# A gated-delta layer with quantized FFN on one core: a new order for the prologue and the first two bodies

## The chip, the cores and the metric

The kernel runs on one NeuronCore of a Trainium2 chip. The metric is the time of one execution in microseconds, and every time below is in microseconds unless it says ns. A chip run of this kernel gives a time, and one execution is also recorded by the hardware profiler.

## What is computed

The input is a hidden state of 16 batches, 256 steps and 128 channels. The reference, cut to what matters:

```python
xn = layernorm(x)
ctrl = xn @ W_ctrl + b_ctrl        # update, angle, cand, q, k, v, alpha, beta, out gate
q, k, v = (heads(silu(conv4(t))) for t in (q_in, k_in, v_in))   # 16 heads of 8
q, k = q / |q|, k / |k|
for t in range(256):               # two recurrences, step after step
    vec = upd * rot(vec @ W_block, angle) + (1 - upd) * silu(cand)
    delta = v - S^T k
    S = alpha * S + beta * outer(k, delta)
    read = S^T q
s = (concat(rms(reads), rms(vecs)) @ W_out + b_out) * sigmoid(out_gate)
g = silu(fp4_linear(silu(fp4_linear(xn, gate)) * fp4_linear(xn, up), down))
out = x + s * g
```

Both recurrences are serial in time. The matrix recurrence on S is folded into pairs of two steps: with two keys, two values and their coefficients at hand, a pair makes one update of S. The FFN quantizes its inputs in blocks of 16.

## The kernel before, in words

The 256 steps are cut into 8 chunks of 32 steps, numbered 0 to 7. A chunk is prepared (layer norm, projections, evacuations, a turn of the layout from channels on partitions to batch and head on partitions), then VectorE walks through its 16 pairs, and afterwards its reads, its FFN and its output are finished. The engines run the chunks in a pipeline: while VectorE is in the body of chunk c, the other engines prepare chunk c + 2 and finish chunks c - 1 and c - 2. All order is written out by hand: each engine has a list before the loop (`before`), a list for each body (`body`, with its own branch for chunk 0) and a list behind it, and every list is worked off in order. Semaphores join the lists. The main counters are `pj_done` (projections done by TensorE), `pj_evac` (projections evacuated by ScalarE, eight to a chunk), `f_evac` (rotations evacuated), `prepb` (steps of the pair preparation, 15 to a chunk) and `st_ready` (square roots of the key and query norms).

**TensorE** projects into two banks, PJ0 and PJ1, in turn (`project`, L1539; `turn`, L1519, waits until the bank is evacuated). The order of a chunk's projections is TURNS (L1528): queries, keys, angles, values, candidates, update gate, alpha/beta, then two rotations of 512 columns (`rotate`, L1554). Queries, keys and values are convolutions of four taps, so that each takes four times the matmuls of the others. The taps' weights are made at the start by spreading a row over 128 partitions in three banks (L1698) and multiplying by the weights on VectorE (L1361). `sumsq` (L1576) sums squares of queries and keys for the norms, `transpose_xq` (L1562) and `gate_up` (L1602) serve the FFN.

**The layout turn.** From chunk 1 on a tile is stored to a scratch in HBM and loaded in the new layout (L349 to L412). In chunk 0 queries with keys, and later the three vector rows, go directly from SBUF to SBUF by 16 DMAs of one batch each, shared by SyncE and ScalarE (`relay_qk`, L241; `relay_rest`, L248); alpha/beta and values go by HBM.

**GpSimd** scales and rounds the quantizer's inputs (L525, L531, L533, L546, L557), takes the angle remainder (L628), makes the vector rows (L635, L642), normalizes and combines keys and queries of the next chunk (`prepb_norm`, L274, and `prepb_pair`, L298) and multiplies out the reads (L566). For chunk 0 VectorE makes the pair preparation and the products of the rotations itself (L1398 to L1402).

**VectorE** runs `pair_step` (L1302). A pair multiplies keys by the state (L1315), reduces (L1320), takes the difference (L1324), makes the outer product (L1327), decays (L1337) and adds (L1345). Between these it makes two steps of the vector recurrence, each a product (L1278) and a reduction (L1285). Between difference and outer product stands `fill`, a side job for that pair: in the first body (`first_fill`, L1404) the input scales x_scale (L1139), the layer norm statistics (L1120), the angle rounding (L1187), the inversions of norms (L1130, L1171), the product of gate and up (L1166) and the scales of the FFN's hidden tile. A body begins with the copy of eight pairs of keys into PSUM (`load_keys`, L1300), and body 0 waits before this for the relayed vector rows (L1489) and for the whole preparation (L1490).

Of the kernel before, what the change touches and what calls it, by code (L numbers as in the profile page):

```python
# [5 lines left out]
NB, NT, D = 16, 256, 128  # L6
# [22 lines left out]
RELAY = 16 * NB  # L29

def build(nc, hidden, wcols, bcols, conv_rows, conv_cols, wblk, wffn_gate, wffn_up, wffn_down,
# [5 lines left out]
    with ExitStack() as ctx:  # L38
# [101 lines left out]
        VV = T_B[:, 400:400 + NG]  # L140
        SS = GATE_B[:, F:F + 4 * CT]
# [17 lines left out]
        names = ("ln_stats ln_aggr ln_std ln_rstd xn_ready pj_done pj_evac f_evac n_ready f_ready sc_ready "  # L159
# [73 lines left out]
        def relaid(semaphores, c):  # L233

            first = 0 if semaphores is lb_v or c % 2 else RELAY - 16
            return semaphores[c % 2], first + 16 * (c // 2 + 1)

        def taken(c, semaphores, stored):
            return (semaphores[0], RELAY) if c == 0 else (stored, 16 * c)

        def relay_qk(eng, b0, b1):  # L241

            eng.wait_ge(s["pj_evac"], 3)
            for b in range(b0, b1):
                eng.dma_start(LB[0][b * HH:(b + 1) * HH, :, 0:2, :].rearrange("q l n t -> q l (n t)"),
                              ZQ[:, b].rearrange("c n t -> c (n t)")).then_inc(lb_qk[0], 16)

        def relay_rest(eng, b0, b1):  # L248

            eng.wait_ge(s["f_evac"], 2)  # L250
            eng.wait_ge(s["rc_done"], 1)
            for b in range(b0, b1):
                eng.dma_start(LB[0][b * HH:(b + 1) * HH, :, 3:6, :].rearrange("q l n t -> q l (n t)"),
                              ZR[:, b].rearrange("c n t -> c (n t)")).then_inc(lb_in[0], 16)
# [74 lines left out]

        @block.sync  # L330
        def _(sp):
# [17 lines left out]
            def store_qk(ch):  # L349
                (k, p), c = ch, num(ch)  # L350
                sp.wait_ge(s["pj_evac"], 8 * c + 3)
# [4 lines left out]

            def load_qk(ch):
                (k, p), c = ch, num(ch)
                sp.wait_ge(zqk_st, 16 * c)
# [5 lines left out]
            def store_v(ch):  # L365
                (k, p), c = ch, num(ch)
                sp.wait_ge(s["pj_evac"], 8 * c + 5)
# [11 lines left out]
            def store_rest(ch):  # L379
# [3 lines left out]
                sp.wait_ge(s["rotated"], c)  # L383
# [5 lines left out]
            def load_rest(ch):  # L389
                (k, p), c = ch, num(ch)  # L390
                sp.wait_ge(z_st, 16 * c)
# [5 lines left out]
            def store_ab(ch):  # L397

                (k, p), c = ch, num(ch)
                sp.wait_ge(s["pj_evac"], 8 * c + 8)  # L400
# [43 lines left out]
            def before():  # L444
# [21 lines left out]
                load_x((1, 0))  # L466
# [53 lines left out]
        def _(pool):  # L520
# [109 lines left out]
            def ret_cand(ch):  # L630
                (k, p), c = ch, num(ch)
                pool.wait_ge(s["pj_evac"], 8 * c + 7)
                if past(c):
                    pool.wait_ge(*taken(c - 1, lb_in, z_st))
# [3 lines left out]
            def rotations(ch):  # L638
                c = num(ch)
                pool.wait_ge(s["pj_evac"], 8 * c + 7)  # L640
# [22 lines left out]
            def before():  # L663
# [10 lines left out]
                for buffer, free in ((SM, out_st), (V2, s["sm"]), (XR[:, :, :].rearrange("q g d -> q (g d)"), s["out_ready"])):  # L674
# [4 lines left out]

                pool.wait_ge(cvd, 4)  # L680
                g.tensor_tensor(wq_h[:, :].rearrange("q (n b) -> q n b", b=QB), wq_src[:, :].rearrange("q (n b) -> q n b", b=QB),
                                bcast(wq_s[:, 3, :], 2, QB), MUL).then_inc(cact, 1)
                angle_rest((0, 0))
# [4 lines left out]
                ret_cand((0, 0))  # L688
                pool.wait_ge(cact, 3)
                g.tensor_tensor(wq_src[:, :].rearrange("q (n b) -> q n b", b=QB), wq_h[:, :].rearrange("q (n b) -> q n b", b=QB),  # L690
                                bcast(wq_s[:, 1, :], 2, QB), MUL).then_inc(cact, 1)

            def body(ch, c):
                nxt, nxt2, prv, prv2 = move(ch, 1), move(ch, 2), move(ch, -1), move(ch, -2)
                if c == 0:
                    x_scaled(ch)
                    angle_rest(nxt)
                    x_round(ch)
                    ret_cand(nxt)
                    rotations(nxt)  # L700
                    x_scaled(nxt)
                    prepb_norm(pool, g.tensor_tensor, nxt)
                    x_round(nxt)
                    prepb_pair(pool, g.tensor_tensor, nxt)
                    angle_rest(nxt2)
                    h_scaled(ch)
                    h_round(ch)
# [41 lines left out]
        def _(act):  # L749
# [6 lines left out]
            def store_ab():  # L756
                act.wait_ge(s["pj_evac"], 8)
# [39 lines left out]
            def copy_xnt(ch):  # L797
                (k, p), c = ch, num(ch)
                act.wait_ge(s["pj_done"], 10 * c + 1)
                src = PJ[0][:, :].rearrange("q (b t) -> q b t", t=CT)  # L800
                if past(c):
                    act.wait_ge(s["pj_done"], 10 * (c - 1) + 8)
# [6 lines left out]
            def evac_qkv(ch, n, first=False):  # L809
                c = num(ch)  # L810
                act.wait_ge(s["pj_done"], 10 * c + (2, 3, 5)[n])
                if past(c):
                    if n == 2:
                        act.wait_ge(zv_st, 16 * c)
                    else:
                        act.wait_ge(*taken(c - 1, lb_qk, zqk_st))
                src = PJ[(1 + n) % 2 if n < 2 else 0][:, :].rearrange("q (b t) -> q b t", t=CT)
# [8 lines left out]
            def evac_cand(ch):  # L826
                c = num(ch)
                act.wait_ge(s["pj_done"], 10 * c + 6)
                if past(c):
                    act.wait_ge(s["rc_done"], c)  # L830
                a.activation(CAND[:, :], PJ[1][:, :], ACT.Silu, bias=b_all[:, 2:3]).then_inc(s["pj_evac"], 1)  # L831

            def evac_ang(ch):
                c = num(ch)
                act.wait_ge(s["pj_done"], 10 * c + 4)
# [4 lines left out]
                a.activation(YA[:, :], PJ[1][:, :], ACT.Identity, bias=ang_bias[:, :], scale=1.0 / TWO_PI)\  # L840
# [9 lines left out]
            def evac_gates(ch):  # L850
                (k, p), c = ch, num(ch)
                act.wait_ge(s["pj_done"], 10 * c + 7)
                if past(2 * c):
                    act.wait_ge(s["f_evac"], 2 * c)
                if past(c - 1):
                    act.wait_ge(s["rotated"], c - 1)
                if past(c):
                    act.wait_ge(s["rc_done"], c)
                a.activation(UPD[:, :], PJ[0][:, :], ACT.Sigmoid, bias=b_all[:, 0:1])  # L859
                a.activation(RET[:, :], PJ[0][:, :], ACT.Sigmoid, bias=neg_bug[:, :], scale=-1.0).then_inc(s["pj_evac"], 1)  # L860
                act.wait_ge(s["pj_done"], 10 * c + 8)
                if past(16 * c):
                    act.wait_ge(ab_st, 16 * c)
                a.activation(AB[:, :], PJ[1][0:32, :], ACT.Sigmoid, bias=b_all[0:32, 6:7]).then_inc(s["pj_evac"], 1)  # L864
# [15 lines left out]

            def norms_sqrt(ch):
# [6 lines left out]
            def evac_rotations(ch):  # L888

                c = num(ch)  # L890
                act.wait_ge(*taken(c - 1, lb_in, z_st))
                for f in range(2):
                    act.wait_ge(s["pj_done"], 10 * c + 9 + f)
# [954 lines left out]
```

## Time and profile before

| what | value |
|---|---|
| runs: lowest, median, highest | 531.17, 532.57, 533.19 |
| profiled execution | 532.92 |
| its span | 531.1 |
| busy VectorE (DVE) | 463.9 (87%) |
| busy TensorE (PE) | 378.3 (71%) |
| busy GpSimd (POOL) | 362.6 (68%) |
| busy ScalarE (ACT) | 229.8 (43%) |

The span runs from the first to the last instruction. A share of busy time is a mean over stages of different kinds, so the time has to be read by stage: the prologue, in which nothing overlaps with a recurrence, the first two bodies, in which the pipeline fills, and the rest.

### The profile page before, as it was taken

What the parts mean: (1) busy time and instruction counts of PE and PEld (TensorE: products, weight loads), DVE (VectorE), ACT (ScalarE), POOL (GpSimd) and SP (SyncE); (2) the same over time, 40 slices, a digit from 0 to 9 for tenths busy, and PEclk for the clock granted to TensorE, in tenths of its full rate; (3) what the DMA queues carried; (4) which work ended last, traced back from release to release, by engine and by line L of the source; (5) the groups of instructions that cost most, each with busy time, mean ns of one, the idle gap of its engine ahead of it and who ended that gap; (6) DMA issues with size and microseconds to landing.
All of it is one profiled execution on the core that took longest, in us unless ns stands there. A gap on an engine that the chain in (4) does not pass through costs nothing.

```text
span 531.1 us, 6001 instructions
## 1 busy us (share of the span) xinstructions
PE 378.3 (71%) x1311; PEld 226.6 (43%) x1311; DVE 463.9 (87%) x1756; ACT 229.8 (43%) x420; POOL 362.6 (68%) x284
## 2 busy tenths in 40 slices
PE   6969659458683797578867885789868385585625
PEld 2333244135233453435363643554555163264514
DVE  4846678935999999999999999999999999999972
ACT  2354653456236534555345434653364225133321
POOL 2350065639968975799658976888698959923951
PEclk9998869868986799769965898579858655566665
DMA  4154328102640545037411752064405410301233
GB/s 128 39 95 71 68 59 184 23 4 65 157 81 1 128 119 106 14 86 183 99 20 34 165 141 49 0 151 129 89 0 133 116 20 0 99 1 21 60 79 79
DMA packets 152106, 41.14 MB, mean 77 GB/s; under 512 B 135236, under 2 KB 150020, under 8 KB 152071
## 3 DMA queue, kind: packets, MB, share of 16 engines
q1 hardware_dynamic: 149326, 39.92, 32.9%
q10 hardware_dynamic: 2744, 0.85, 0.9%
q8 instruction: 10, 0.16, 0.1%
q14 instruction: 26, 0.20, 0.1%
HBM read 21.36 MB, written 18.09 MB: 74 GB/s over the span
## 4 chain that ended last, share of the span: by engine, by line
DVE 57%; PE 14%; POOL 12%; ACT 7%; issue 6%; DMA 2%; SPq 1%; ACTq 1%; DVEq 0%; POOLq 0%
DVE MP L1315 7%; DVE R L1206 6%; DVE S L1337 6%; DVE D_B L1320 6%; DVE D_B L1327 5%; DVE VP L1278 4%; DVE D_B L1285 3%; POOL PQ L566 3%; PE PJ L1547 3%; DVE S L1345 3%; DVE D_B L1139 2%; PE PJ L1559 2%; DVE ln_sd L1132 2%; DVE HID L1166 2%; PE GATE_B L1585 1%
## 5 line engine op out<-in xcount | busy, mean ns | idle before, releaser
L1547 PE MATMUL PJ<-XC,w_tap 128*128 128x512 f32 x192 | 92.6, 629 | 4.5 <-ACT XC L804 4.1
L566 POOL TENSOR_TENSOR PQ<-S,Q 128x2048 f32<-128x2048 f32 (+4 forms) x25 | 73.4, 2969 | 3.5 <-DVE S L1345 3.4
L1547 PEld LDWEIGHTS PJ<-XC,w_tap 128*128 128x128 f32 x192 | 38.3, 202 | 50.2 <-issue 43.6
L1337 DVE SCALAR_TENSOR_TENSOR S<-S,GA,D_B 128x64 f32<-128x64 f32 x256 | 59.2, 273 | 0.0
L1278 DVE TENSOR_TENSOR VP<-LB,D_B 128x48 f32<-128x48 f32 x256 | 57.9, 226 | 0.0
L1315 DVE TENSOR_TENSOR MP<-S,K_B 128x256 f32<-128x256 f32 x128 | 53.6, 419 | 4.1
L1327 DVE TENSOR_TENSOR D_B<-K_B,DT 128x256 f32<-128x256 f32 x128 | 54.0, 422 | 1.0
L1320 DVE TENSOR_REDUCE D_B<-MP 128x32 f32<-128x256 f32 x128 | 53.5, 418 | 0.0
L1285 DVE TENSOR_REDUCE D_B<-VP 128x16 f32<-128x48 f32 x256 | 51.7, 202 | 0.0
L1559 PE MATMUL PJ<-YA,w_rot 128*128 128x512 f32 x32 | 27.7, 1018 | 31.2 <-ACT RET L860 29.6
L1614 PE MATMUL UP_B<-w_gu,XQT 128*128 128x352 f32 x64 | 29.8, 552 | 26.5 <-DVE HID L1166 23.5
L1585 PE MATMUL GATE_B<-SQ,ident 128*128 128x128 f32 x128 | 28.3, 410 | 27.5 <-ACT SQ L878 27.5
L525 POOL TENSOR_TENSOR HID<-HID,h_s 128x1408 f32<-128x1408 f32 x8 | 20.7, 2588 | 38.3 <-DVE h_s L1145 38.3
L1206 DVE TENSOR_REDUCE R<-PQ 128x256 f32<-128x2048 f32 (+5 forms) x18 | 38.7, 2151 | 7.9 <-POOL PQ L566 6.0
L531 POOL TENSOR_TENSOR HID<-HM,HID 128x1408 f32<-128x1408 f32 x8 | 25.3, 3159 | 22.7 <-ACT HM L785 22.7
L1585 PEld LDWEIGHTS GATE_B<-SQ,ident 128*128 128x128 f32 x128 | 26.1, 311 | 29.9 <-ACT SQ L878 29.9
L1345 DVE TENSOR_TENSOR S<-S,D_B 128x128 f32<-128x128 f32 x128 | 36.7, 286 | 0.0
L908 ACT ACTIVATE SG<-GATE_B 128x352 f32<-128x352 f32 x32 | 14.8, 461 | 44.1 <-PE UP_B L1614 43.9
L1550 PE MATMUL PJ<-XC,w_all 128*128 128x512 f32 (+1 forms) x64 | 32.5, 604 | 0.6 <-ACT ZV L824 0.6
L1632 PE MATMUL T_B<-ident,HID 128*128 128x128 f32 (+1 forms) x96 | 20.9, 338 | 16.4 <-ACT HQT L916 10.8
L1609 PE MATMUL GATE_B<-w_gu,XQT 128*128 128x352 f32 x64 | 29.3, 544 | 4.6 <-ACT SG L908 4.1
L1644 PE MATMUL O_B<-w_dn,HQT 128*128 128x128 f32 (+1 forms) x192 | 32.4, 317 | 0.0
(217 smaller groups left out, 930.0 us busy)
## 6 DMA issues: line engine op xcount, KB each, us to landing
z_scratch<-ZR SPq DMA_DIRECT2D x7, 768.0 KB, 4.2
LB<-z_scratch SPq DMA_DIRECT2D x7, 768.0 KB, 5.3
OC<-reads_scratch SPq DMA_DIRECT2D x16, 256.0 KB, 3.0
qk_scratch<-ZQ SPq DMA_DIRECT2D x7, 512.0 KB, 3.3
LB<-qk_scratch SPq DMA_DIRECT2D x7, 512.0 KB, 4.1
v_scratch<-ZV SPq DMA_DIRECT2D x8, 256.0 KB, 3.1
LB<-v_scratch SPq DMA_DIRECT2D x8, 256.0 KB, 3.4
reads_scratch<-VH SPq DMA_DIRECT2D x8, 256.0 KB, 2.6
```

Source lines behind the costliest of these rows:

```text
L566: g.tensor_tensor(PQ[x][:, m0:m1, :, 0:HD].rearrange("q m (h j) i -> q (m h) j i", j=HD), S[:, slot:slot + n].rearrange("q m h j i -> q (m ...
L1206: ins = v.tensor_reduce(R[:, x, m0:m1, :].rearrange("q m l -> q (m l)"), PQ[x][:, m0:m1, :, :].rearrange("q m l i -> q (m l) i"), AX.X, ADD)
L1278: v.tensor_tensor(VP[:, :, :].rearrange("q (g e) f -> q g e f", e=2), LB[p][:, :, 3:6, t].rearrange("q (g e) f -> q g e f", e=2), bcast(VR ...
L1285: v.tensor_reduce(VR[:, slot, :, 0:2], VP[:, :, :].rearrange("q (g e) f -> q g e f", e=2), AX.X, ADD)\
L1315: v.tensor_tensor(MP[:, :, :, :, :], bcast(S[:, slot], 1, 2), bcast(keys[:, 0:2, :].rearrange("q x (h i) -> q x h i", i=HD), 3, HD), MUL). ...
L1320: v.tensor_reduce(PD.rearrange("q l x -> q x l"), MP[:, :, :, :, :].rearrange("q x h j i -> q x (h j) i"), AX.X, ADD).then_inc(s["pred"], 1)
L1327: v.tensor_tensor(OP.rearrange("q x (h j i) -> q x h j i", j=HD, i=HD), bcast(keys[:, 2:4, :].rearrange("q x (h i) -> q x h i", i=HD), 3, HD),
L1337: ins = v.scalar_tensor_tensor(S[:, new, hl].rearrange("q j i -> q (j i)"), S[:, slot, hl].rearrange("q j i -> q (j i)"), GA[p][:, hl, m:m ...
L1345: v.tensor_tensor(S[:, new].rearrange("q h j i -> q (h j i)"), S[:, new].rearrange("q h j i -> q (h j i)"), OP[:, 1], ADD).then_inc(s["sta ...
L1547: ins = mm(o, w_tap[:, TAP_OF[u], j, :], XC[:, :, j:j + CT], start=(j == 0), stop=(j == TAPS - 1))
L1559: mm(PJ[f][:, :], w_rot[:, f].rearrange("q g e -> q (g e)"), YA[:, :], start=True, stop=True)\
L1585: ins = mm(SS.rearrange("q (h t) -> q h t", h=2), ident[:, :], SQ[:, :, :].rearrange("q (h i) t -> q h i t", i=HD)[:, :, i, :], start=(i = ...
```

## The change

TensorE projects chunk 0 in another order: keys, alpha/beta, values, angles, update gate, candidates, the rotations, and queries last; it spreads the keys' and values' taps ahead of everything and the queries' taps later. Only the keys of chunk 0 are relayed inside SBUF (12 DMAs by SyncE, 4 by ScalarE); queries and vector rows go by HBM. The norms of chunk 0 are made for keys (`k0_*`) and queries apart, the pair preparation is split into `prep_keys` on VectorE and `prep_queries` on GpSimd, and body 0 begins after `prep_keys`. Its vector recurrence starts at pair 6 (LAG), with three steps to a pair and one more in pairs 6 and 7. The products of the rotations of chunk 0 go to GpSimd. The side jobs of body 0 and the lists of the engines for the first two chunks stand in a new order. The diff, cut to its core:

```diff
+DONE0 = {"xnt": 1, "k": 2, "ab": 3, "v": 4, "ang": 5, "gates": 6, "cand": 7, "rot": 8, "q": 10}
+EVAC0 = {"xnt": 1, "k": 2, "ab": 3, "v": 4, "ang": 5, "cand": 6, "gates": 7, "q": 8}
+LAG = 6
+KEYS_SP = 12
...
# SyncE, before
-                relay_qk(sp, 0, 11)
+                relay_keys(sp, 0, KEYS_SP)
                 store_v((0, 0))
                 load_v((0, 0))
-                relay_rest(sp, 0, 10)
+                store_rest((0, 0))
+                store_queries()
+                load_x((1, 0))
+                load_rest((0, 0))
+                load_queries()
...
# GpSimd, body 0
-                    x_scaled(ch)
+                    x_scaled(nxt)
                     angle_rest(nxt)
-                    x_round(ch)
+                    x_round(nxt)
+                    prep_queries(pool, g.tensor_tensor)
                     ret_cand(nxt)
                     rotations(nxt)
-                    x_scaled(nxt)
                     prepb_norm(pool, g.tensor_tensor, nxt)
-                    x_round(nxt)
+                    h_scaled(ch)
                     prepb_pair(pool, g.tensor_tensor, nxt)
+                    h_round(ch)
                     angle_rest(nxt2)
-                    h_scaled(ch)
-                    h_round(ch)
                     ret_cand(nxt2)
                     rotations(nxt2)
...
# ScalarE, before, the new list from the first projection on
+                x_offset((0, 0))
+                evac_qkv((0, 0), 1, first=True)
+                evac_ab((0, 0))
+                store_ab()
+                relay_keys(act, KEYS_SP, NB)
+                evac_qkv((0, 0), 2, first=True)
+                load_ab()
+                evac_ang((0, 0))
+                a.activation(warm[:, :], eps[:, 0:1], ACT.Sqrt)
+                squares_keys()
+                norms_sqrt_half(1, s["k0_st"], s["k0_ss"])
+                ln_sqrt((0, 1))
+                sine((0, 0))
+                evac_cand((0, 0))
+                evac_gates((0, 0))
+                ln_normal((0, 1))
+                evac_rotations((0, 0))
+                evac_qkv((0, 0), 0, first=True)
+                copy_xnt((0, 1))
...
+                out_gate((0, 0))
+                copy_xqt((0, 0))
+                evac_qkv((0, 1), 0)
# ScalarE, body 0, the new list
+                    evac_qkv(nxt, 1)
+                    evac_ang(nxt)
+                    x_offset(nxt)
+                    silu_gate(ch, 0)
+                    evac_qkv(nxt, 2)
+                    silu_gate(ch, 1)
+                    evac_cand(nxt)
+                    silu_gate(ch, 2)
+                    sine(nxt)
+                    silu_gate(ch, 3)
+                    squares_queries()
+                    norms_sqrt_half(0, s["st_ready"], s["ss_ready"])
+                    ln_sqrt(nxt2)
+                    evac_gates(nxt)
+                    evac_ab(nxt)
+                    evac_rotations(nxt)
+                    squares(nxt)
+                    ln_normal(nxt2)
+                    norms_sqrt(nxt)
+                    copy_xnt(nxt2)
+                    copy_xqt(nxt)
+                    h_offset(ch)
...
# VectorE, the side jobs of body 0
+                if m == 1: x_scale(nxt)
+                elif m == 3: angle_round(nxt)
+                elif m == 5: ln_stats(nxt2); ln_aggregate(nxt2)
+                elif m == 8: inv_norms_half(0, s["st_ready"], s["ri_ready"]); ln_inverse(nxt2)
+                elif m == 9: query_dots(); h_scale(ch)
+                elif m == 10: inv_norms(nxt)
+                elif m == 12: pair_dots(nxt); angle_round(nxt2)
+                elif m == 13: ln_stats(nxt3); ln_aggregate(nxt3)
+                elif m == 15: ln_inverse(nxt3)
+                if m in (4, 6, 7, 8): h_mul(ch, (4, 6, 7, 8).index(m))
...
# TensorE, before, from the queries of chunk 0 on, and body 0
+                project((0, 0), 9, -1)
                 transpose_xn((0, 1))
...
+                out_gate((0, 0))
+                pe.wait_ge(wt_ev, 3)
+                transpose_xq((0, 0))
+                project((0, 1), *TURNS[0])
...
+                    project(nxt, *TURNS[1])
+                    project(nxt, *TURNS[2])
+                    gate_up(ch, 0)
+                    project(nxt, *TURNS[3])
+                    gate_up(ch, 1)
+                    project(nxt, *TURNS[4])
+                    gate_up(ch, 2)
                     project(nxt, *TURNS[5])
+                    gate_up(ch, 3)
+                    sumsq_half(0, s["sq_ready"], s["ss_ready"])
                     project(nxt, *TURNS[6])
                     rotate(nxt)
+                    sumsq(nxt)
                     transpose_xn(nxt2)
...
                     transpose_xq(nxt)
+                    for u, col in TURNS:
+                        project(nxt2, u, col)
                     rotate(nxt2)
                     out_gate(nxt)
                     sumsq(nxt2)
```

## Rows read from the trace of the kernel before

**Rows 1.** The timeline of VectorE, the copies of keys that begin bodies 0 and 1.

```profile
start us, us, engine line op out<-in xcount [idle before <-releaser]
47.68 0.69 DVE L1300 COPY K_B<-KK 128x512 f32<-128x512 f32 x1 [4.29 <-DMA LB<-ZR]
...
114.79 0.68 DVE L1300 COPY K_B<-KK 128x512 f32<-128x512 f32 x1
```

**Rows 2.** The list of waits of VectorE from 47 to 200, longest sum first.

```profile
engine line waited for: us in total, times, longest us
DVE ln_sd L1130 <- ACT ln_sd L768: 11.0, 2, 5.5
DVE R L1206 <- POOL PQ L566: 4.5, 1, 4.5
DVE sr L1171 <- ACT sr L886: 4.4, 1, 4.4
DVE K_B L1300 <- DMA LB<-ZR: 4.3, 1, 4.3
DVE D_B L1139 <- POOL XH L546: 2.5, 1, 2.5
DVE HID L1166 <- ACT SG L908: 1.9, 1, 1.9
```

**Rows 3.** TensorE in eight stretches: third spread, projections, sums, transposes, rotations, sums.

```profile
core 0: us, PE busy (x), PEclk, DMA share, GB/s
7.39:9.10 1.71, 1.71 (x3) 1.00 0.35 100
10.93:17.60 6.67, 6.67 (x9) 1.00 0.22 61
33.09:35.00 1.91, 1.91 (x17) 1.00 0.30 49
34.97:37.70 2.73, 2.73 (x16) 1.00 0.80 153
41.05:46.25 5.20, 5.20 (x9) 0.70 0.66 74
46.25:49.70 3.45, 3.45 (x9) 1.00 0.00 0
61.64:65.08 3.44, 3.44 (x4) 0.57 0.11 19
73.57:77.35 3.78, 3.78 (x17) 0.50 0.10 27
```

**Rows 4.** The timeline of ScalarE in the prologue and at the end of body 0.

```profile
18.13 0.67 ACT L824 ACTIVATE ZQ<-PJ,conv_bias 128x464 f32<-128x464 f32 x1
...
22.19 3.97 ACTq L245 DMA_DIRECT2D LB<-ZQ  x5
...
28.46 1.28 ACT L859 ACT_TABLE_LOAD   x1
29.76 0.69 ACT L859 ACTIVATE UPD<-PJ,b_all 128x512 f32<-128x512 f32 x1
...
31.98 1.06 ACT L878 ACTIVATE SQ<-LB 128x1024 f32<-128x1024 f32 x1 [0.40 <-ACT AB L864]
...
112.78 0.30 ACT L768 ACTIVATE ln_sd<-ln_mv,eps 128x4 f32<-128x4 f32 x1
...
115.75 1.04 ACT L878 ACTIVATE SQ<-LB 128x1024 f32<-128x1024 f32 x1
```

**Rows 5.** The timeline of SyncE's queue, its two sets of relays.

```profile
22.18 7.73 SPq L245 DMA_DIRECT2D LB<-ZQ  x11
...
33.84 7.36 SPq L253 DMA_DIRECT2D LB<-ZR  x10
```

**Rows 6.** The page's DMA issues, with the median time from issue to landing.

```profile
LB<-z_scratch SPq DMA_DIRECT2D x7, 768.0 KB, 5.3
```

**Rows 7.** GpSimd in four stretches: norms; coefficients and angle remainder; scaling; rounding of HID.

```profile
core 0: us, POOL busy (x), PEclk, DMA share, GB/s
82.76:86.74 3.98, 3.90 (x4) 1.00 0.95 254
93.01:100.83 7.82, 7.58 (x13) 1.00 0.22 35
105.34:107.93 2.59, 2.59 (x1) 0.50 0.18 32
115.92:124.95 9.03, 8.87 (x3) 0.63 0.00 1
```

More of the change, by code:

```diff
@@ L233, in relaid, with relay_keys, done, evacuated @@
         def relaid(semaphores, c):
-            first = 0 if semaphores is lb_v or c % 2 else RELAY - 16
+            first = RELAY if semaphores is lb_qk and c % 2 == 0 else 0
             return semaphores[c % 2], first + 16 * (c // 2 + 1)
[L238 to L243, printed above, removed]
+        def relay_keys(eng, b0, b1):
+            eng.wait_ge(s["pj_evac"], EVAC0["k"])
             for b in range(b0, b1):
[L245 to L254, printed above, removed]
+                eng.dma_start(LB[0][b * HH:(b + 1) * HH, :, 1, :], ZQ[:, b, 1, :]).then_inc(lb_qk[0], 16)
+        def done(c, what):
+            return 10 * c + (DONE0 if c == 0 else DONE)[what]
+        def evacuated(c, what):
+            return 8 * c + (EVAC0 if c == 0 else EVAC)[what]
         def even(t, n):
@@ L691, in before @@
                                 bcast(wq_s[:, 1, :], 2, QB), MUL).then_inc(cact, 1)
+                ret_cand((0, 0))
+                rotations((0, 0))
             def body(ch, c):
@@ L1300, in load_keys, with vec_places @@
                 v.tensor_copy(KB, KK[p][:, m:m + KPAIRS, :, :]).then_inc(s["kb"], 1)
+            def vec_places(ch, m):
+                if num(ch):
+                    return {1: (2 * m, 0), 2: (2 * m, 1), 4: (2 * m + 1, 0), 5: (2 * m + 1, 1)}
+                first = 3 * (m - LAG) + min(max(m - LAG, 0), 2)
+                return {n: (first + (n - 1) // 2, (n - 1) % 2) for n in range(1, 7)} if m >= LAG else {}
             def pair_step(ch, m, fill):
@@ L1340, in pair_step @@
                 ins.then_inc(s["decay"], 1)
-                vec_step(ch, t0 + 1, 1)
+                if places.get(5, (0, 0))[1]:
+                    vec_step(ch, *places[5])
+                else:
+                    vec(5)
                 if m == KPAIRS - 1:
@@ L1519, in turn @@
             def turn(c, u):
-                if u < 2:
+                if c == 0:
+                    if u == 9:
+                        pe.wait_ge(s["f_evac"], 1)
+                    elif u > 1:
+                        pe.wait_ge(s["pj_evac"], u - 1 if u < 7 else (EVAC0["gates"], EVAC0["cand"])[u - 7])
+                elif c == 1 and u < 2:
+                    pe.wait_ge(*((s["f_evac"], 2) if u == 0 else (s["pj_evac"], EVAC0["q"])))
+                elif u < 2:
                     if past(2 * c - 1 + u):
@@ L1588, in sumsq, with sumsq_half @@
                 ins.then_inc(s["ss_ready"], 1)
+            def sumsq_half(n, ready, semaphore):
+                pe.wait_ge(ready, 1)
+                if n == 0:
+                    pe.wait_ge(s["sg"], NG)
+                for i in range(HD):
+                    ins = mm(SS.rearrange("q (h t) -> q h t", h=2)[:, :, n * CT:(n + 1) * CT], ident[:, :],
+                             SQ[:, :, n * CT:(n + 1) * CT].rearrange("q (h i) t -> q h i t", i=HD)[:, :, i, :],
+                             start=(i == 0), stop=(i == HD - 1))
+                ins.then_inc(semaphore, 1)
             def reads_meansq(ch):
```

337 lines of the change are left out of this document (198 added, 139 removed).

## The prediction

> **What bounds the kernel now.** I read VectorE's list of waits between the first chunk's recurrence and the third's, then its timeline for the points where a body begins, then the other three engines' timelines and stretches for what it waits for. VectorE loads a chunk's first keys at 47.68 and the next chunk's at 114.79 [rows 1], so the first body lasts 67.11. Its waits sum to 11.0 + 2.5 + 1.9 = 15.4 there, none of them for VectorE's own work: 11.0 is for the layer-norm roots of ScalarE [rows 2]. So the first body has 51.7 of work, 3.23 for each of 16 pairs with its side work. The second body waits 4.4 for the norms of chunk 2 and 4.5 for GpSimd's first product of the reads [rows 2]; after that this list has no wait up to 200. VectorE therefore bounds the kernel from the middle of the second body on, and what the change is worth is how much earlier or later VectorE gets there. In front of the first body it waits 4.3 for the relay of the vector rows [rows 2].
>
> **The earlier start.** The third bank of spread taps, 1.71 [rows 3], no longer stands ahead of the first transposes, so the key projection starts at 10.93 - 1.71 = 9.22. As the first projection it takes 6.67 (the column of the clock reads 1.00 there, yet a later projection takes 3.45; I go by the duration) [rows 3] and ends at 15.9; its evacuation with the three single steps took from 17.60 to 18.80 [rows 3, 4], 1.2, so keys lie ready at 17.1. SyncE issues twelve relays at 0.70 each [rows 5]; the last starts at 24.8. Before, the last one started at 29.2 and the squares, which need all of them, began at 31.98 [rows 4, 5], so landing takes 2.8 at most: 27.6. ScalarE is no faster: from 17.1 it has three table loads of 1.28, four relays of 0.79 (3.97 for five), alpha/beta 0.7, values 1.2, angles 0.7 and two issues with a one-column activation, some 0.9 (an estimate below one relay each): 27.6 too [rows 4]. The squares of the keys are half of 1.06, say 0.6. Their sums are unpriced: 1.91 at the full clock and 3.78 at 0.50 for twice the columns [rows 3], so between 0.95 and 3.78; sixteen weight loads remain, so I take 1.6, nearer the full clock's row. The keys' sums are there at 29.8.
>
> VectorE's path from squares to the end of the preparation took 47.68 - 4.3 - 31.98 = 11.4 [rows 1, 2, 4]. For the keys alone it is shorter, so the first body starts at 39.0 at the latest, 8.7 or more before 47.68, and its first six pairs do not need the vector rows. These come by one store and one load of at most 5.3 each [rows 6], after ScalarE's rotations near 40 and GpSimd's product. SyncE's wait for that store holds the query store, chunk 2's input and both loads behind it; all the same they land by about 55, before the pair that asks for them.
>
> **Where the start goes.** The fourth pair now rounds the angles of chunk 1, and VectorE is in order, so the whole recurrence stands behind that wait. VectorE would get there by 39.0 + 3 x 3.23 = 48.7. The angles come much later. ScalarE, which also stands still for the keys until 27.6, has a root and two small activations (0.6), two table loads (2.56) and four overlapping activations of 512 columns (0.69 each at most, 2.5) between 29.8 and the gates at 35.5 [rows 4]. TensorE then does in order: the rotations of chunk 0, 3.44 since it idled for over 5 before (the row at clock 0.57, the same shape after a pause); the query projection, between 3.45 and 5.20 [rows 3], 4.3 taken as the clock is likely on its way up; four transposes and the output gate, 2.73; thirteen more transposes at the same 0.17 an instruction, 2.2; projections of chunk 1's queries and keys, 6.9; the angles, a quarter of one projection, 0.9 and their evacuation 0.75 [rows 3]. That is 35.5 + 21.2 = 56.7. So VectorE stalls by 8 to 10 at its fourth pair, and the earlier start is gone.
>
> **From there to chunk 1's norms.** Four pairs on, 12.9, the third product of gate and up is made at 69.6. The last up-projection and its SiLU (1.2, estimated for 352 columns from 0.9 and 0.69 for 512) release the query squares at 70.8: 0.6, half sums 2.9 (bounds 0.95 and 3.78; TensorE is mostly idle there, so nearer the slow row), root and small root 0.6, a table load 1.28, gates 1.27: 77.5. Rotations of chunk 1: the row has 3.44 at a clock of 0.57, which makes 1.96 at the full one [rows 3]; bursts stand closer here, and I take the middle, 2.7. Evacuation 0.7, squares 1.06, sums between 1.91 and 3.78, 2.85 taken, root and VectorE's reciprocal 1.35 (an estimate: each below the 1.06 of the squares, with eight times the columns): 86.1. In the kernel before GpSimd starts on these norms at 82.76 [rows 7].
>
> **From the norms to the second body.** GpSimd does before: norms 3.98, the pair coefficients and the angle remainder 7.82 [rows 7]. Its remainder was ready at 100.83 and VectorE began the second body at 114.79: 13.96 of sine, gates, rotations, output gate and the layer-norm root for which the last pair waits [rows 1, 2, 7]. After the change the activation products 2.59 and 9.03 stand in front of that remainder: 3.98 + 2.59 + 7.82 + 9.03 = 23.4, and then 13.4, as a copy of 512 columns (0.6) leaves that stretch of ScalarE. So the second body begins at 86.1 + 36.8 = 122.9, 8.1 late.
>
> The second body gives most back. ScalarE's two activations on HM stood between the layer-norm root at 112.78 and the squares at 115.75 [rows 4]; now they come earlier, which takes 2.97 less the 0.2 of the root, 2.76, off the 4.4 wait. GpSimd's reads product no longer waits behind the activation products, so the 4.5 wait goes too. The sum is 8.1 - 2.76 - 4.5 = **+0.85**.
>
> The remaining edits cost nothing on this path. The lag makes the same 32 vector steps, three or four to a pair from the seventh pair on; VectorE's work stays, and if steps that stand closer wait for one another, the stalls of 8 and more in this body cover it. Without these stalls it would be paid in full. The input scales of chunk 0 and chunk 1's layer norm moved off VectorE into a prologue that waits for keys. The split stores and loads of SyncE all have over 5 of slack.
>
> One price in the trace is worth a check against the notes. The table load took 1.28 and the activation behind it started 0.02 later, at 29.76 [rows 4]. The Trainium skill, "ScalarE: Activation LUTs", section "What ACT_TABLE_LOAD costs", puts a switch at about 2.66, load and a drain; this trace shows no drain. By that rule the five loads up to the gates would cost some 6.9 more, which speaks against a prologue that changes tables so often; the sum goes by the row.
>
> The profiled execution has 532.92 around its span of 531.1; the median shown is 532.57, 0.35 below. So 533.8 for such an execution, **533.4** for the median. A measurement of this kernel can tell about 0.5%, 2.66, from no change, so I forecast no difference that counts.
>
> **Rivals.** First, slower: the relays crawl. The second set of sixteen relays ran from 33.84 until 47.68 [rows 1, 2, 5], 13.8 for pieces of 384 bytes; the keys' pieces are 128 bytes, and if a piece costs the same whatever its size, they land at 17.1 + 13.8 = 30.9 instead of 27.6. ScalarE stands behind them, so all of 3.3 arrives: 536.7. It decides as soon as the landing is over 1.8 late. The first set, with 256 bytes, speaks against it. Chance 0.16. In a sentence by itself: the Trainium skill, "DMA: Bandwidth & Descriptors", section "Why small descriptors are slow (HBM only)", says that transfers inside SBUF do not suffer from small pieces, which would leave 27.6; the 4.3 wait for the second set is against it.
>
> Second, slower by the clock: if TensorE stays at the lower level in each short burst, the query projection costs 0.9 more, the half sums 0.9, the rotations 0.7 and chunk 1's sums 0.9: 536.8. Chance 0.14. The 2.66 table switch would give about 540; chance 0.02.
>
> Third, faster by the clock: all those bursts at the upper level take off 0.65, 1.5, 0.85, 1.95, 0.75 and 0.95, 6.65 in all: 526.7. For it speaks that TensorE's work lies denser now; against it the rows at 0.50 to 0.57 after each pause [rows 3]. Chance 0.18.
>
> Fourth, the start carries through: the angles of chunk 1 come in time, the waits sum to 15.4 as before, and at least 8.7 stays: 523.9 or less. The order of TensorE's list speaks against it. Chance 0.10.
>
> **How the numbers follow.** Same 0.40 for the forecast; slower 0.16 + 0.14 + 0.02 = 0.32; faster 0.28. The range takes in both clock cases and the two slower ones together (540.2), and leaves out most of the fourth and of the table rule: 526.5 to 540.
>
> **What would show it.** Keys loaded for the first body before 39; a wait of 8 or more on the angle rounding in the fourth pair; another before the chunk-2 angles; the second body's keys near 123; no wait for the reads product in it. If the first body shows waits below 20 in all, or the second starts before 115, my chain through TensorE and GpSimd is wrong. If the squares of the keys start after 30, the relays were.

## The result: 1.2% slower, and the profile after

The changed kernel takes 539.66 in the median of four runs (537.90 to 540.58), against 532.80 for the kernel before in its four: a ratio of 1.0119, 95% interval 1.0088 to 1.015. A second set of four, with runs of the kernel before beside it, gave 538.93 and 1.0112 (1.0097 to 1.0127). So it is slower by more than the 0.5% that can be told, where no difference was forecast; the time lies near the upper end of the range.

| what | before | after |
|---|---|---|
| profiled execution | 532.92 | 538.96 |
| its span | 531.1 | 537.1 |
| busy VectorE | 463.9 | 465.6 |
| busy ScalarE | 229.8 | 241.0 |

The timeline of VectorE after: the first copies of keys of bodies 0, 1 and 2, and between them the two roundings of angles.

```profile
37.13 0.69 DVE L1397 COPY K_B<-KK 128x512 f32<-128x512 f32 x1
...
58.87 0.43 DVE L1292 TENSOR_SCALAR YN<-YA 128x512 f32<-128x512 f32 x1 [11.43 <-ACT YA L911]
...
104.56 1.88 DVE L1292 TENSOR_SCALAR YN<-YA 128x512 f32<-128x512 f32 x1 [8.54 <-ACT YA L911]
...
128.64 0.68 DVE L1397 COPY K_B<-KK 128x512 f32<-128x512 f32 x1
...
186.17 0.68 DVE L1397 COPY K_B<-KK 128x512 f32<-128x512 f32 x1
```

Against [rows 1] body 0 begins 47.68 - 37.13 = 10.55 earlier, and body 1 begins 128.64 - 114.79 = 13.85 later. Body 0 lasts 91.5 in place of 67.1. Body 1 gives back: it takes 57.53, and in the kernel before, whose third body began at 180.00, it took 65.21, so 7.68 less. What is left, 6.17, stays nearly constant to the end (6.0 in the span). The list of waits of VectorE from 30 to 200 shows what filled body 0 (of the third line 4.0, and of the last line 1.3, lie outside it):

```profile
engine line waited for: us in total, times, longest us
DVE YN L1292 <- ACT YA L911: 20.0, 2, 11.4
DVE ln_sd L1226 <- ACT ln_sd L837: 11.3, 1, 11.3
DVE sr L1271 <- ACT sr L965: 6.1, 2, 4.0
DVE sr L1267 <- ACT sr L973: 3.4, 2, 2.0
```

The wait for the relayed rows in [rows 2] is gone, and so is the one for the reads product; the first body now waits 20.0 for angles, 11.3 for the layer-norm root in its last pair and 4.1 for roots of norms, 35.4 in all. Without these waits it takes 56.1, where the body before took 51.7. What was late lies on the other engines. ScalarE's timeline between the keys' norms and the gates of chunk 0:

```profile
31.47 0.32 ACT L965 ACTIVATE sr<-GATE_B,eps 128x64 f32<-128x64 f32 x1 [2.90 <-PE GATE_B L1737]
31.68 0.29 ACT L837 ACTIVATE ln_sd<-ln_mv,eps 128x4 f32<-128x4 f32 x1
31.99 1.28 ACT L919 ACT_TABLE_LOAD   x1
33.28 0.63 ACT L919 ACTIVATE YA<-YA 128x512 f32<-128x512 f32 x1
33.93 1.28 ACT L902 ACT_TABLE_LOAD   x1
35.22 0.69 ACT L902 ACTIVATE CAND<-PJ,b_all 128x512 f32<-128x512 f32 x1
35.93 1.28 ACT L930 ACT_TABLE_LOAD   x1
37.22 0.69 ACT L930 ACTIVATE UPD<-PJ,b_all 128x512 f32<-128x512 f32 x1
37.81 0.68 ACT L931 ACTIVATE RET<-PJ,neg_bug 128x512 f32<-128x512 f32 x1
```

Three table loads stand between the root and the gates, not two: sine, candidates and gates each have one. And TensorE's timeline shows that the keys' sums, ready to start when the squares ended at 28.57, waited behind projections of the same list:

```profile
26.02 3.68 PE L1689 MATMUL PJ<-XC,w_all 128*128 128x512 f32 x4 [2.38 <-ACT ZV L895]
29.54 1.89 PE L1737 MATMUL GATE_B<-SQ,ident 128*128 128x64 f32 x16
```

TensorE in four stretches after: half sums of the queries, rotations of chunk 1, rotations of chunk 2, output gate.

```profile
core 0: us, PE busy (x), PEclk, DMA share, GB/s
...
73.27:77.50 4.23, 3.65 (x17) 0.57 0.01 2
80.69:84.40 3.71, 3.67 (x4) 0.54 0.10 18
...
116.66:120.35 3.69, 3.69 (x4) 0.50 0.10 18
120.35:124.50 4.15, 4.08 (x11) 0.50 0.00 0
```

In each the granted clock is near 0.5, the lower level of 1.2 GHz. The half sums stand behind a pause of 1.07 and the two sets of rotations behind 1.32 and 6.07; the output gate follows its rotations at once. GpSimd's timeline from the norms of chunk 1 to the angle remainder of chunk 2, the places where body 0 loses most:

```profile
90.22 1.28 POOL L290 TENSOR_TENSOR Q<-LB,sr 128x512 f32<-128x512 f32 x1 [2.72 <-DVE sr L1267]
...
94.17 2.59 POOL L592 TENSOR_TENSOR HID<-HID,h_s 128x1408 f32<-128x1408 f32 x1
...
102.98 3.17 POOL L598 TENSOR_TENSOR HID<-HM,HID 128x1408 f32<-128x1408 f32 x1
106.23 3.23 POOL L600 TENSOR_TENSOR HID<-HM,HID 128x1408 f32<-128x1408 f32 x1
...
112.08 1.27 POOL L695 TENSOR_TENSOR YA<-YA,YN 128x512 f32<-128x512 f32 x1
```

Beside [rows 7] the norms start 7.46 later (90.22 for 82.76). The remainder ends at 113.35, 23.13 behind the start of the norms; it was 18.07 before, 5.06 less. The activation products in front of it take 11.65; against them 6.27 no longer stands there, the rounding of chunk 1's inputs with the wait for it (86.74 to 93.01 in [rows 7]), and the other work took 0.3 less. From there to body 1 it takes 15.29 where it took 13.96. These are all of the 13.85: 7.46 + 5.06 + 1.33.

### The profile page after: what moved, and what is told of

It reads as the page before. It is cut to its first block, busy times and chain, and to the rows that moved or that the text cites. A ratio compares the mean times of both kernels' runs of the same rounds, so it can differ in the third digit from the quotient of the medians.

```text
span 537.1 us, 6040 instructions
## 1 busy us (share of the span) xinstructions
PE 380.0 (71%) x1327; PEld 226.0 (42%) x1327; DVE 465.6 (87%) x1749; ACT 241.0 (45%) x435; POOL 367.3 (68%) x289
## 4 chain that ended last, share of the span: by engine, by line
DVE 65%; PE 14%; POOL 8%; issue 6%; ACT 6%; ACTq 1%; DMA 0%; SPq 0%; DVEq 0%; POOLq 0%
DVE S L1453 7%; DVE MP L1428 7%; DVE D_B L1435 7%; DVE D_B L1443 6%; DVE R L1303 6%; DVE VP L1375 5%; DVE D_B L1382 4%; DVE S L1464 4%; PE PJ L1686 3%; DVE D_B L1235 3%; DVE HID L1262 2%; PE PJ L1698 2%; DVE ln_sd L1228 2%; POOL PQ L633 2%; DVE K_B L1397 1%
## 5 line engine op out<-in xcount | busy, mean ns | idle before, releaser
L1686 PE MATMUL PJ<-XC,w_tap 128*128 128x512 f32 x192 | 90.4, 615 | 2.2 <-ACT XC L873 1.8
L1698 PE MATMUL PJ<-YA,w_rot 128*128 128x512 f32 x32 | 29.2, 1066 | 34.7 <-ACT RET L931 34.7
L1382 DVE TENSOR_REDUCE D_B<-VP 128x16 f32<-128x48 f32 x256 | 51.7, 202 | 0.1
L1726 PE MATMUL GATE_B<-SQ,ident 128*128 128x128 f32 x112 | 24.4, 405 | 26.4 <-ACT SQ L952 26.4
L1689 PE MATMUL PJ<-XC,w_all 128*128 128x512 f32 (+1 forms) x64 | 36.3, 668 | 7.1 <-ACT ZQ L895 4.7
L1726 PEld LDWEIGHTS GATE_B<-SQ,ident 128*128 128x128 f32 x112 | 22.5, 308 | 29.1 <-ACT SQ L952 29.1
L1784 PE MATMUL T_B<-ident,HID 128*128 128x128 f32 (+1 forms) x96 | 21.1, 341 | 16.5 <-ACT HQT L1004 12.3
```

Of the source, the lines that this page charges most:

```text
L1382: v.tensor_reduce(VR[:, slot, :, 0:2], VP[:, :, :].rearrange("q (g e) f -> q g e f", e=2), AX.X, ADD)\
L1686: ins = mm(o, w_tap[:, (TAP_OF if c else TAP_OF0)[u], j, :], XC[:, :, j:j + CT], start=(j == 0), stop=(j == TAPS - 1))
L1698: mm(PJ[f if c else 1 - f][:, :], w_rot[:, f].rearrange("q g e -> q (g e)"), YA[:, :], start=True, stop=True)\
L1726: ins = mm(SS.rearrange("q (h t) -> q h t", h=2), ident[:, :], SQ[:, :, :].rearrange("q (h i) t -> q h i t", i=HD)[:, :, i, :], start=(i = ...
```

## The experiments

The theory: the end of body 0 is set by one chain through ScalarE, TensorE and GpSimd, from the keys' norms over the gates of chunk 0, the projections of chunk 1, its activations and norms and the angle remainder of chunk 2 to the layer-norm root, and not by when VectorE starts. The rivals: VectorE's own order sets it, or the early start is worth its time. All kernels are edits of the changed one. Each was run beside the kernel before, so ratios are compared, and with them the point where body 1 begins (128.64 after; 128.94 when the changed kernel was repeated).

**The changed kernel again.** 

> The changed kernel itself once more, beside the other three on one chip. Its ratio to the kernel before was 1.0119 (1.0088 to 1.015); expected again 1.009 to 1.015, with the second body's keys near 128.6 and waits of 11.4 and 8.5 on the angle rounding.

1.0112, waits of 11.6 and 8.5, body 1 at 128.94: as expected. One link differed all the same. The squares of the keys began 1.54 earlier, at 26.42 for 27.96, but their sums ran at a granted clock of 0.50 and took 3.52 in place of 1.89, so that the gates of chunk 0 were done at 38.63, 0.14 later:

```profile
28.06 3.52 PE L1737 MATMUL GATE_B<-SQ,ident 128*128 128x64 f32 x16
```

**The start held back.**

```diff
 dve.wait_ge(s["prep0"], 13)
+dve.wait_ge(s["f_evac"], 2)
```

> Edit: VectorE may begin body 0 only when ScalarE has evacuated both rotations of chunk 0, near 43 instead of 37. Theory (the chain of ScalarE, TensorE and GpSimd sets the end of body 0, and the early start is waited away at the fourth pair): the wait of 11.4 on the angle rounding shrinks to about 5.6, the second body's keys stay at 128.6 within 0.3, and the time is the changed kernel's within 0.5. Rival (the early start is worth its time): the second body and the end come some 5.8 later.

Ratio 1.0122 (1.0099 to 1.0144). VectorE's waits from 30 to 200:

```profile
DVE YN L1292 <- ACT YA L911: 14.0, 2, 8.5
...
DVE K_B L1397 <- issue: 6.0, 1, 6.0
```

The body began at 42.43, the 6.0 stand in front of it, and the wait on the angles of chunk 1 fell by as much, from 11.4 to 5.44. Body 1 began at 127.91; of the 0.73 by which that is early, 0.63 were there in the keys' root already (30.84 for 31.47). So six microseconds of the early start are worth nothing, and the rival falls.

**The candidates ahead of the sine.**

```diff
-sine((0, 0))
 evac_cand((0, 0))
+sine((0, 0))
 evac_gates((0, 0))
```

> Edit: in the prologue ScalarE evacuates the candidates ahead of the sine, so that one table load (1.28) between sine and SiLU should fall away. Theory (the first body's end is set by a chain through ScalarE, TensorE and GpSimd that begins at the keys' norms): the gates of chunk 0, at 38.5 in the changed kernel, come 1.3 earlier, the angles of chunk 1 too, the second body's keys at 127.3 instead of 128.6, and the time falls by about 1.3. Rival (VectorE's work sets the end of the first body): no change beyond 0.3.

Ratio 1.0069 (1.0041 to 1.0097). ScalarE's timeline, and TensorE's query half sums:

```profile
31.39 0.31 ACT L965 ACTIVATE sr<-GATE_B,eps 128x64 f32<-128x64 f32 x1 [2.87 <-PE GATE_B L1737]
...
31.91 1.28 ACT L902 ACT_TABLE_LOAD   x1
33.20 0.69 ACT L902 ACTIVATE CAND<-PJ,b_all 128x512 f32<-128x512 f32 x1
33.79 0.62 ACT L919 ACTIVATE YA<-YA 128x512 f32<-128x512 f32 x1
34.43 1.28 ACT L930 ACT_TABLE_LOAD   x1
35.72 0.69 ACT L930 ACTIVATE UPD<-PJ,b_all 128x512 f32<-128x512 f32 x1
...
74.31 2.00 PE L1737 MATMUL GATE_B<-SQ,ident 128*128 128x64 f32 x16 [1.07 <-ACT SQ L961]
```

One load is gone: behind the SiLU the sine needs none. The gates start 1.50 earlier, 1.42 of it after the root, and body 1 begins 1.20 earlier, at 127.44. VectorE's own work does not set the end, then. But the gain was not handed on link by link: the last SiLU of body 0 ended 0.47 later (73.74 for 73.27), behind matmuls that took longer, and then the query half sums took 2.00 in place of 3.67. So it is partly luck that the end agrees with the forecast so well. The profiled executions differ by 1.47 and the medians by 2.2 to 3.0, more than the 1.2; two of the eight runs, which have no profile to show, lie 2 to 4 below the others, and that does not explain all of it.

**The angle remainder ahead of the rounding, on GpSimd.**

```diff
 prepb_pair(pool, g.tensor_tensor, nxt)
+angle_rest(nxt2)
 h_round(ch)
-angle_rest(nxt2)
```

> Edit: in the first body GpSimd takes the angle remainder of chunk 2 ahead of the three rounding products of the hidden tile instead of behind them. Theory: the remainder is taken at 105 instead of 112.1; ScalarE's sine stands behind the values and candidates of chunk 2 (109.3), so sine and all behind it come 4.1 earlier: second body's keys at 124.5, time down by about 4. Rival (the rounding products are needed early by something else, or VectorE is the limit): less than 1.

Ratio 0.9972 (0.9952 to 0.9991), span 529.2: some 8, twice the forecast. GpSimd, then TensorE, in the timelines of this kernel; the last two rows are two stretches of TensorE with the clock in the third column, as above:

```profile
105.08 1.27 POOL L695 TENSOR_TENSOR YA<-YA,YN 128x512 f32<-128x512 f32 x1 [2.04 <-DVE YN L1292]
106.32 3.17 POOL L598 TENSOR_TENSOR HID<-HM,HID 128x1408 f32<-128x1408 f32 x1
```

```profile
112.64 1.99 PE L1698 MATMUL PJ<-YA,w_rot 128*128 128x512 f32 x4 [1.85 <-ACT RET L931]
...
112.60:114.64 2.04, 2.00 (x5) 1.00 0.20 38
114.64:116.80 2.16, 2.12 (x10) 1.00 0.03 2
```

The remainder starts 7.0 earlier (105.08 for 112.08). The sine starts only 4.0 earlier (109.39 for 113.38), since values and candidates stand ahead of it on ScalarE: these 4 were the forecast. The rest is TensorE: it idles 1.85 before the rotations in place of 6.07, and from the first rotation until ScalarE takes up the output gate it is 4.16 in place of 7.83, at a granted clock of 1.00. Together 7.67, and body 1 begins at 120.97, 7.67 earlier.

**TensorE kept busy.** Seven matmuls whose output nobody reads, ahead of the rotations of chunk 2.

```diff
+pe.wait_ge(s["hmul"], NG)
+for _ in range(7):
+    mm(UP_B[:, :], ident[:, :], XNT[0][:, :, :].rearrange("q b t -> q (b t)"), start=True, stop=True)
 rotate(nxt2)
 out_gate(nxt)
```

> Edit: TensorE makes seven matmuls of 512 columns into a free bank between the projections of chunk 2 and its rotations, so that it is busy just before the rotations. The extra products go nowhere. Theory: the clock stays at its upper level; rotations 2.0 instead of 3.7 and the output gate 2.2 instead of 4.1, second body's keys at 125, time down by 3 to 3.5. Rival (the clock of these bursts is not on the path): no change.

Ratio 1.006 (1.0041 to 1.0079). TensorE's timeline, and two such stretches:

```profile
109.97 6.28 PE L1913 MATMUL UP_B<-XNT,ident 128*128 128x512 f32 x14
116.10 1.98 PE L1698 MATMUL PJ<-YA,w_rot 128*128 128x512 f32 x4
...
116.13:118.00 1.87, 1.87 (x5) 1.00 0.20 35
118.00:120.30 2.30, 2.23 (x11) 1.00 0.00 0
```

The same work at the same place, now 4.16, so 3.67 less by the clock alone, and body 1 begins at 124.43. Of these 4.21, 0.54 come from a prologue that was earlier throughout (keys copied at 36.59). This is the second half of what the former edit gained.

**VectorE's side jobs later.** The rounding of angles from the fourth pair to the seventh, the products of gate and up to the eighth to eleventh pair (the code counts from 0), the norms and dots two or three pairs later.

```diff
-elif m == 3:
+elif m == 6:
     angle_round(nxt)
...
-if m in (4, 6, 7, 8):
-    h_mul(ch, (4, 6, 7, 8).index(m))
+if m in (7, 8, 9, 10):
+    h_mul(ch, (7, 8, 9, 10).index(m))
```

> Edit: in the first body VectorE rounds the angles of chunk 1 in the seventh pair instead of the fourth, and the side jobs behind it move by two to four pairs. Theory: the wait of 11.4 shrinks to some 2, but the chain needs the four products of gate and up, which now stand in consecutive pairs: the fourth SiLU comes about 2.4 earlier (70.9), the second body's keys at 126, time down by about 2.4. Rival A (VectorE's stall itself is the cost): 8 or more. Rival B (nothing but GpSimd and ScalarE counts): 0.

Ratio 1.0076 (1.005 to 1.0102). VectorE's waits, and TensorE's query half sums:

```profile
DVE ln_sd L1226 <- ACT ln_sd L837: 16.6, 1, 16.6
DVE YN L1292 <- ACT YA L911: 11.2, 2, 9.6
...
73.55 2.00 PE L1736 MATMUL GATE_B<-SQ,ident 128*128 128x64 f32 x16 [1.07 <-ACT SQ L961]
```

The wait at the angles of chunk 1 fell to 1.57, and most of what VectorE won it waited away in its last pair: 16.6 for 11.3. Body 1 began at 126.76, 1.9 earlier, and GpSimd started the norms at 88.35 for 90.22. The last SiLU ended only 0.30 earlier (72.97 for 73.27), or 1.34 when the keys' root, 1.04 later in this run, is taken off; this much VectorE no longer held up. The rest is the half sums, 2.00 in place of 3.67. So VectorE's order has a share, and it acts through the chain, but most of the 1.9 is the clock of one burst, and whether the new order brought that clock is not shown.

**A further link: HM's activations behind the angles of chunk 2.**

```diff
 copy_xqt(nxt)
-h_offset(ch)
 evac_qkv(nxt2, 0)
 evac_qkv(nxt2, 1)
 evac_ang(nxt2)
+h_offset(ch)
```

with the edit of GpSimd above. 

> Edit: as in e2_angles_ahead, and ScalarE makes the two activations on HM behind the evacuation of chunk 2's angles, not ahead of chunk 2's queries. In e2 these angles were evacuated at 103.9 behind a wait of 6.05 for GpSimd's first product on HID and 2.85 of activations; TensorE could have projected from about 91. Theory: angles near 99 to 100, sine near 104.5 instead of 109.4, VectorE's wait for the layer-norm root (5.0 in e2) gone and its wait at the twelfth pair 4 shorter, so the second body's keys near 116.5 and the time 4 to 4.5 below e2, at a ratio near 0.989. Rival (GpSimd, whose rounding of HID now ends later than the second body begins, delays the reads products by up to 4): the second body begins earlier but waits for the reads, and the time stays at e2's 0.997.

Ratio 0.9919 (0.9895 to 0.9944), 528.33. The angles (98.59) and the sine (105.14) came where they were expected. Body 1 began at 119.68 and not at 116.5, as rotations and output gate fell back to the lower clock. The rotations in the timeline, and two stretches of TensorE that hold them and the output gate:

```profile
108.40 3.06 PE L1698 MATMUL PJ<-YA,w_rot 128*128 128x512 f32 x4 [3.34 <-ACT RET L931]
...
108.00:112.00 4.00, 3.60 (x5) 0.65 0.12 20
112.00:116.00 4.00, 3.47 (x10) 0.50 0.00 0
```

From the sine to the root it took 12.3, and 9.3 in the two kernels in which this stretch ran at 1.00; the 3.0 between them nearly make up what body 1 lacks. VectorE's wait for the layer-norm root was not gone but 9.0, and the clock accounts for 3.0 of that alone. The rest is that VectorE came to its last pair earlier: its wait for the angles of chunk 2 was 2.64, where the edit of GpSimd alone left 8.54. The rival, a wait for the reads products, did not come.

**Both, with the candidates first.** 

> Edit: e7 and e1 together (candidates ahead of the sine in ScalarE's prologue, which saves one table load of 1.28). Theory: everything from the gates of chunk 0 to the norms of chunk 1 is one chain, so the 1.2 that e1 took off the changed kernel comes off here too: 1.0 to 1.3 below e7. Rival (with the waits of VectorE shortened the chain no longer ends last and VectorE's own work does): no difference to e7 within 0.3.

526.69, ratio 0.9885 (0.9849 to 0.9922), below the kernel before by 1.15%. Body 1 began at 115.44. The profiled runs differ by 4.6, more than the link's 1.3. Of this the clock gave 1.38 at the query half sums (2.00 for 3.38) and 1.30 as it rose again within the output gate (11.0 from sine to root), and the keys' root was 0.53 earlier. The medians differ by 1.6, but the runs of the two kernels overlap, as do the intervals, so the times alone do not show the gain of 1.0 to 1.3. The rival does not fit: VectorE still waits 9.3 and 7.7.

**The idle matmuls there too.** 

> Edit: e17 with the seven idle matmuls of e5 ahead of the rotations of chunk 2. In e7 the stretch from the sine to the layer-norm root took 12.3, in e17 11.0, against 9.3 in e5 and e2; TensorE waits 3.3 for the gates there and then showed 0.50 to 0.65 in e7. Theory (what e7 lacked of its forecast is the clock after that pause): 9.3 again, so about 1.7 below e17's profiled run and 1.5 to 3 below its median: 524 to 525, ratio near 0.984. Rival (the dummies delay the rotations as much as they give back): within 0.5 of e17.

526.96, ratio 0.9906 (0.9872 to 0.9939): no gain. The clock was at 1.00 and the rotations took 1.88, but they started at 106.94, behind the idle matmuls, where they started at 104.62 without. The seven were sized for a pause of 6.07, and this one has 3.35. The rival holds.

**The last wait moved into body 1.** The inversion of the layer-norm root of chunk 3 goes from the last pair of body 0 to the fourth of body 1, and the side jobs of body 1 stand later:

```diff
-elif m == 15:
-    ln_inverse(nxt3)
...
+elif m == 3:
+    inv_norms(nxt)
+    ln_inverse(nxt2)
...
+elif m == 14:
+    ln_inverse(nxt3)
```

> Edit: e17, and VectorE inverts chunk 3's layer-norm root in the fourth pair of the second body, beside chunk 2's norms, not in the last pair of the first; the other side jobs of the second body stand one to three pairs later. Theory: the wait of 7.7 at the end of the first body only stands there because that job does, so the second body begins near 108 instead of 115.4; part of it comes back as waits on chunk 2's norms, on the activations and on chunk 3's angles, 2 to 4 in all, and the time falls 4 to 6 below e17, to about 522. Rival (the chain bounds the second body as much as the first): all 7.7 come back as waits before the third body, and the time is e17's within 1.

530.45, ratio 0.9975 (0.9951 to 0.9998), where the version it was made from has 0.9885: it is slower by 0.9%. VectorE's keys, bodies 1, 2 and 3, and ScalarE's normalization of chunk 3:

```profile
107.06 0.68 DVE L1397 COPY K_B<-KK 128x512 f32<-128x512 f32 x1
124.59 1.65 ACT L847 ACTIVATE XN<-X,ln_sd 128x128 f32<-128x128 f32 x4 [8.51 <-DVE ln_sd L1228]
...
171.87 0.69 DVE L1397 COPY K_B<-KK 128x512 f32<-128x512 f32 x1
...
235.06 0.68 DVE L1397 COPY K_B<-KK 128x512 f32<-128x512 f32 x1
```

Body 1 began 8.4 earlier and body 2 only 0.3: body 1 waits 3.1 for reads, 2.5 for activations, 2.1 for angles and 0.6 for a root, 8.3 in all, where its source waits 0.5. Body 2 then waits 6.6 for an activation. The moved jobs held ScalarE up twice. The inversion in the fourth pair kept it standing for 8.51 in front of chunk 3's normalization, which began at 124.59 and in its source at 117.72, with the activations and angles of body 1 behind it; the inversion in the fifteenth pair kept it standing for 1.82 in front of the next one, with gates, output gate and body 2's activation behind it. So the loss is that of jobs that the chain needs and that came later. Whether the chain would bound body 1 as much without these holds is not shown.

## Why the prediction was right in its range and wrong in its sum

**What held.** The time, 539.66, lies within 526.5 to 540, but that is luck: the upper end adds up two slower rivals, of which the relays did not come at all and the clock came in part, and 3.81 of the loss came from terms that neither of them has (the third load, the queue, the output gate). The mechanism was as forecast: the early start (at most 39.0 forecast, 37.13 measured) went into a wait at the fourth pair, forecast at 8 to 10 and measured at 11.43; the held start shows that nothing else became of it. A second wait came before the angles of chunk 2. Body 1 gave back 7.68 where 7.26 was forecast, and the wait for the reads product went. The relays did not crawl: the squares of the keys began at 27.96, 27.6 forecast, and at 26.42 in the repeat. The activation products in front of the remainder make its stretch 23.13 (23.4 forecast). The lag cost nothing that shows in the time. VectorE's work in body 0 did not stay, though: 56.1 without the waits for 51.7, of which 1.45 is the second rounding of angles (1.88 for 0.43); the wait of 11.3 in the last pair covers it, as the prediction said of its stalls.

**What failed** is the size of terms on that chain, and with it the forecast of no difference: body 1 was forecast at 122.9 and began at 128.64, 5.74 later, and the end sum of +0.85 became +6.04. Step by step:

- *The gates of chunk 0*, forecast at 35.5, were done at 38.49: +2.99. I counted two table loads after the root; there were three, 1.28. I costed the keys' sums by their own duration and not by their place in TensorE's list, where the projections of the gates and candidates stood in front: 0.97. The squares were 0.36 late, the sums 0.29 longer (1.89 for 1.6). In the repeat this split was another, with earlier squares and sums of 3.52, for the same end.
- *From the gates to the last SiLU* 35.3 was forecast and 34.78 measured: -0.52.
- *The query half sums* took 3.67, forecast 2.9; from the SiLU to chunk 1's gates this made +0.67.
- *From these gates to chunk 1's norms* 8.6 was forecast and 9.58 measured, +0.98. The rotations took 3.67, forecast 2.7. The sums of chunk 1 took 2.05, below the 2.85 taken, but their root found the layer norm and a table load in front of it until 88.79.
- *GpSimd's stretch*: -0.27.
- *From the remainder to body 1* 13.4 was forecast and 15.29 measured: +1.89. I took the old stretch less a copy. In it the output gate's matmuls had run from 108.32 to 110.84, 2.52, as the clock rose again in them; after the change they took 4.08 at 0.50.

These add up to 5.74. The third load and the queue make 2.25 of it, three bursts at the lower clock 3.30 (half sums 0.77, rotations 0.97, output gate 1.56), and the rest nearly cancels. The clock rival was right about two of its four bursts (half sums, rotations) and wrong about the other two, and it did not name the output gate, which cost most; so its 536.8 was nearer the truth for partly wrong reasons. (The query projection took 4.12, as the sum had it, and chunk 1's sums 2.05.) The table rule of the Trainium skill ("ScalarE: Activation LUTs", "What ACT_TABLE_LOAD costs") did not decide here either: in the timeline above each load takes 1.28 and the next activation starts 0.01 after it, with no drain to be seen. It was one more load, not a dearer one.

The loss isn't the prologue's alone. The order of GpSimd by itself turns the change from 1.2% slower to 0.3% faster than the kernel before (less than 0.5%, though its interval lies below 1), and half of that is TensorE's clock. In the sum the 9.03 of rounding ahead of the remainder stood with its own price only; the pause that it makes on TensorE and what that pause costs afterwards were left out.

What stays open: why the prologue shifts between runs of these kernels, and what the clock did in the runs that weren't profiled; for the best version these spread from 524.5 to 528.24. Of the shift some parts can be seen. The first keys of body 0 are copied between 36.59 and 38.17 where the start is not held. The first matmul waits for a row by DMA and begins between 3.62 and 4.24, the first projection takes 5.26 to 6.70 (with the column of the clock at 1.00 both in the changed kernel and in its repeat), and the keys' sums take 1.89 to 3.52.

## What to carry to other kernels

When a consumer starts earlier, look first for its next wait: here six microseconds of start moved into a wait and changed nothing. Cost a chain by the places of its links in each engine's list, not by durations alone, and count the table loads of the new order one by one. And when work is put in front of a link, add what the pause does to the next engine: a late remainder of angles cost 4 at ScalarE's sine and nearly as much again in TensorE's clock. Before a gain is credited to an edit, compare the clock of each burst: two of the gains here stood partly in a burst that the edit did not touch.

## What was not expected of the hardware

Seven idle matmuls of 512 columns made the fourteen that followed faster by 3.67 in sum, 7.83 to 4.16: the granted clock was 1.00 in place of 0.50. With no idle matmuls and a pause of 1.85 it was 4.16 as well; after a pause of 3.08, in the last kernel above, too (4.16 at 1.00); after pauses of 3.34 and 3.35 the rotations ran at 0.63 and 0.57 and the output gate at 0.50 and 0.88. The last pause alone does not tell the level: behind a pause of 1.07 the query half sums took 3.38 to 3.68 in six traces after the change and 2.00 in the five others, those with the candidates first or the side jobs late.

The number of table loads depends on the order. Square root, sine, SiLU took a load each; square root, SiLU, sine took one load for the last two. So the description of ScalarE ahead, which counts SiLU and sine as one table, holds for a sine behind a SiLU and not for a sine behind a square root.
